# Two-layer kernel on one core: order of VectorE's work in the second FFN half, residual loads along the first pass, and who makes the low parts at the turn of batches

## The diff under test

In the second half VectorE makes the low parts of unit s+2 first and the sums of unit s+3 after them. The residual tiles are loaded one at a time, every second unit from unit 4 on, and GpSimd adds the bias to each of them four units after its load was issued. The bias row is loaded at unit 7. At the turn of the batches VectorE makes all low parts of batch 1, in steps of two tiles, and the sums of activations one tile a step; the steps of the high parts move with them. In the first half ScalarE makes the high part of the activations after the weights' high part and the step's work on PSUM, where it made it ahead of them; this holds for both batches.

```diff
+DVE_SPLITS = [(0, p) for p in (P1, P6, P5, P3)] + [(1, p) for p in PRODUCT_ORDER]
+POOL_SPLITS = [(0, p) for p in (P2, P7, P4)]
+SPLIT_HIGH = {1: (0, P6), 3: (0, P7), 5: (0, P5), 7: (0, P4), 9: (0, P3),
+              100: (1, P1), 102: (1, P2), 108: (1, P6), 114: (1, P7), 116: (1, P5), 118: (1, P4), 120: (1, P3)}
+SPLIT_LOW = {1: (0, P6), 3: (0, P7), 5: (0, P5), 7: (0, P4), 9: (0, P3)}
+
+TURN = {}
+for i, p in enumerate((P1, P2, P6, P7, P5, P4, P3)):
+    step = (101, 103, 109, 115, 117, 119, 121)[i]
+    TURN.update({step: (p, (0, 1)), step + 1: (p, (2, 3))})
+TURN_S3 = 111
+for k in range(KH):
+    TURN.update({105 + k: (None, (k,)), TURN_S3 + k: (None, (k,))})
+ACC_LOADS = {4 + 2 * i + 2 * (i >= ST): divmod(i, ST) for i in range(2 * ST)}
...
-        SPLIT_HIGH = {1: (0, P6), 3: (0, P7), 5: (0, P5), 7: (0, P4), 9: (0, P3),
-                      100: (1, P1), 102: (1, P2), 104: (1, P6), 108: (1, P7), 109: (1, P5), 110: (1, P4), 112: (1, P3)}
-        SPLIT_LOW = {1: (0, P6), 3: (0, P7), 5: (0, P5), 7: (0, P4), 9: (0, P3),
-                     101: (1, P1), 103: (1, P2), 105: (1, P6), 109: (1, P7), 110: (1, P5), 111: (1, P4), 113: (1, P3)}
...
@@ sync: second half @@
-                if u == 3:
-                    sp.wait_ge(sem["f1_done"], B * UNITS)
-                    sp.wait_ge(sem["spilled"], 16 * ST)
-                    for st in range(ST):
-                        sp.dma_start(acc[0][:, st, :], x_mid[0][st]).then_inc(sem["acc_in"], 16)
-                if u == 6:
+                if u in ACC_LOADS:
+                    b, st = ACC_LOADS[u]
+                    if st == 0 and b == 0:
+                        sp.wait_ge(sem["f1_done"], B * UNITS)
+                        sp.wait_ge(sem["spilled"], 16 * ST)
+                    elif st == 0:
+                        sp.wait_ge(sem["spilled1"], 16 * KT)
+                    if ST * b + st >= 4:
+                        sp.wait_ge(sem["bb2_added"], ST * b + st - 3)
+                    sp.dma_start(acc[b][:, st, :], x_mid[b][st]).then_inc(acc_in[st % 4], 16)
+                if u == 7:
...
                     sp.dma_start(bb2_b[:], bb2.partition_broadcast(P)).then_inc(sem["bb2_in"], 16)
-                    sp.wait_ge(sem["spilled1"], 16 * KT)
-                    for st in range(ST):
-                        sp.dma_start(acc[1][:, st, :], x_mid[1][st]).then_inc(sem["acc_in"], 16)
@@ gpsimd: second half @@
-                if 4 <= s < 4 + 2 * ST:
-                    i = s - 4
+                if s - 4 in ACC_LOADS:
+                    b, st = ACC_LOADS[s - 4]
                     pool.wait_ge(sem["h2l_ready"], s + 1)
...
+                    pool.wait_ge(sem["bb2_in"], 16)
+                    pool.wait_ge(acc_in[st % 4], 16 * ((ST * b + st) // 4 + 1))
+                    nc.gpsimd.tensor_tensor(acc[b][:, st, :], acc[b][:, st, :], bb2_b[:], ALU.add)\
                         .then_inc(sem["bb2_added"], 1)
@@ scalar: first half, the same block moved behind the work on PSUM @@
             for s in range(1, B * UNITS + 1):
-                if s in SPLIT_HIGH:
-                    b, p = SPLIT_HIGH[s]
-                    if b == 0 and p in (P4, P3):
-                        act.wait_ge(sem["spilled"], 16 * ST)
-                    high_act(b, p)
                 if s + 2 < B * UNITS:
                     high1(s + 2)
...
+                if s in SPLIT_HIGH:
+                    b, p = SPLIT_HIGH[s]
+                    if b == 0 and p in (P4, P3):
+                        act.wait_ge(sem["spilled"], 16 * ST)
+                    high_act(b, p)
@@ vector: first half @@
-            def low_act(b, p):
-                for k in range(KH):
+            def low_act(b, p, ks=range(KH)):
+                for k in ks:
...
-                if s in (102, 103):
-                    for k in (2 * (s - 102), 2 * (s - 102) + 1):
-                        s1_s2(1, k)
+                if s in TURN:
+                    p, ks = TURN[s]
+                    if p is not None:
+                        low_act(1, p, ks)
+                    elif s < TURN_S3:
+                        s1_s2(1, *ks)
+                    else:
+                        s4_s3(1, *ks)
...
-                if s in (106, 107):
-                    for k in (2 * (s - 106), 2 * (s - 106) + 1):
-                        s4_s3(1, k)
@@ vector: second half @@
             for s in range(UNITS2):
+                if s + 2 < UNITS2:
+                    low2(s + 2)
                 if s + 3 < UNITS2:
                     right_sums(s + 3)
-                if s + 2 < UNITS2:
-                    low2(s + 2)
```

More of the change, by code:

```diff
@@ L198, in build @@
     for n in (
-            "const_in", "tables_in", "spread_in", "l1_in0", "l1_in1", "xr_in", "xr1_in", "bb2_in", "acc_in", "spilled",
+            "const_in", "tables_in", "spread_in", "l1_in0", "l1_in1", "xr_in", "xr1_in", "bb2_in", "spilled",
             "spilled1", "spilled2", "out_done",
@@ L236, in build @@
     wq_in = [nc.alloc_semaphore(f"wq_in{i}") for i in range(2)]
+    acc_in = [nc.alloc_semaphore(f"acc_in{i}") for i in range(4)]
     zr_in = [nc.alloc_semaphore(f"zr_in{i}") for i in range(2)]
@@ L441, in _ @@
                     if u == 12:
-                        sp.wait_ge(sem["fa_lo_dve"], 4 * KH * B)
-                        sp.wait_ge(sem["fa_lo_pool"], 3 * KH * B)
+                        sp.wait_ge(sem["fa_lo_dve"], KH * len(DVE_SPLITS))
                         for q1 in range(2):
@@ L540, in act_source @@
                             P3: (k + KH, 0)}[p])
-        DVE_SPLITS = (P1, P6, P5, P3)
-        POOL_SPLITS = (P2, P7, P4)
         def fa_hi_at(b, p, k):
@@ L548, in fa_lo_at @@
         def fa_lo_at(b, p, k):
-            if p in DVE_SPLITS:
-                return "fa_lo_dve", KH * len(DVE_SPLITS) * b + KH * DVE_SPLITS.index(p) + k + 1
-            return "fa_lo_pool", KH * len(POOL_SPLITS) * b + KH * POOL_SPLITS.index(p) + k + 1
-        SPLIT_HIGH = {1: (0, P6), 3: (0, P7), 5: (0, P5), 7: (0, P4), 9: (0, P3),
-                      100: (1, P1), 102: (1, P2), 104: (1, P6), 108: (1, P7), 109: (1, P5), 110: (1, P4), 112: (1, P3)}
-        SPLIT_LOW = {1: (0, P6), 3: (0, P7), 5: (0, P5), 7: (0, P4), 9: (0, P3),
-                     101: (1, P1), 103: (1, P2), 105: (1, P6), 109: (1, P7), 110: (1, P5), 111: (1, P4), 113: (1, P3)}
+            if (b, p) in DVE_SPLITS:
+                return "fa_lo_dve", KH * DVE_SPLITS.index((b, p)) + k + 1
+            return "fa_lo_pool", KH * POOL_SPLITS.index((b, p)) + k + 1
         @block.gpsimd
@@ L611, in _ @@
             for s in range(1, B * UNITS + 1):
-                if s in SPLIT_LOW and SPLIT_LOW[s][1] in POOL_SPLITS:
+                if s in SPLIT_LOW and SPLIT_LOW[s] in POOL_SPLITS:
                     low_act(*SPLIT_LOW[s])
@@ L823, in _ @@
                         if st == 0:
-                            act.wait_ge(sem["fa_lo_dve"], KH * len(DVE_SPLITS))
-                            act.wait_ge(sem["fa_lo_pool"], KH * len(POOL_SPLITS))
+                            for p1 in (P3, P4):
+                                name, v = fa_lo_at(0, p1, KH - 1)
+                                act.wait_ge(sem[name], v)
                         for k in range(KT):
@@ L1028, in s4_s3 @@
                 dve.wait_ge(sem["fs2_ready"], KH * b + k + 1)
-                dve.wait_ge(sem["fa_lo_pool"], fa_lo_at(b, P2, k)[1])
+                name, v_ = fa_lo_at(b, P2, k)
+                dve.wait_ge(sem[name], v_)
                 nc.vector.tensor_tensor(fn_src(k + KH, 0), fn_src(k + KH, 0), fn_src(k, 0), ALU.subtract)\
@@ L1186, in _ @@
                     nc.vector.tensor_tensor(hk[:, left_], bank, upart[q % 2][:], ALU.add).then_inc(sem["c12_ready"], 1)
-                if s in SPLIT_LOW and SPLIT_LOW[s][1] in DVE_SPLITS:
+                if s in SPLIT_LOW and SPLIT_LOW[s] in DVE_SPLITS:
                     low_act(*SPLIT_LOW[s])
-                if s in (102, 103):
-                    for k in (2 * (s - 102), 2 * (s - 102) + 1):
-                        s1_s2(1, k)
+                if s in TURN:
[6 more added lines that the diff above has]
+                        s4_s3(1, *ks)
                 if s == 2:
```

## The computation

```python
xn = _ln(x, g_ssm, b_ssm)
...
ssm_out = jnp.einsum('btjr,bjrc->btrc', M, xn) + x
fn = _ln(ssm_out, g_ffn, b_ffn).reshape(b, s, d * d)        # 2 x 1024 x 1024
h = jax.nn.gelu(fn @ W1 + bb1, approximate=False)           # W1: 1024 x 4096
y = (h @ W2 + bb2).reshape(b, s, d, d)                      # W2: 4096 x 1024
return ssm_out + y
...
t, p, g = Wt x, Wp x, Wg x      # second layer, per batch
z = Wz y(t, p, g)
return zn + x
```

## The kernel as it stood

| what | before |
|---|---|
| time, median of 3 | 1876.7 us (1876.3 to 1878.59) |
| the profiled execution | 1873.27 us, span 1871.5 us |
| PE busy | 1700.9 us (91%), 7500 matmuls |
| DVE / ACT / POOL busy | 1022.6 / 643.8 / 264.5 us |
| mean granted clock of TensorE | 0.965 |
| share of PE in the chain that ended last | 62%, then DVE 15%, DMA 12% |
| matmuls from 840 to 860 us, clock there | 52, 0.83 |
| TensorE's waits for the low part of the left tile (`hr_l`), 960 to 1510 us | 38.4 us in 20 waits |
| GpSimd's four low parts of P2 at the turn (L568) | 437.09 to 443.57 us |

### Its profile

The page is one execution under the profiler, slowest core; times in us unless marked ns, Lnnn a source line. Parts: engine busy times, 40 slices in busy tenths (PEclk is TensorE's granted clock), DMA queues, the critical chain, the costliest instruction groups (busy, mean ns, idle before and its releaser), DMA issues.

```text
span 1871.5 us, 19615 instructions
## 1 busy us (share of the span) xinstructions
PE 1700.9 (91%) x7500; PEld 1380.7 (74%) x7500; DVE 1022.6 (55%) x1364; ACT 643.8 (34%) x960; POOL 264.5 (14%) x194
## 2 busy tenths in 40 slices
PE   4678999998899999998998889999977899999995
PEld 2467778776678888787877678888755688888884
DVE  4996567858577777654435454435554411441134
ACT  5456553344434343422222223233311211343133
POOL 2431000102100000006100012200000112225222
PEclk9889999999899999999999999999988899999998
DMA  6214336421277676696455556447655411124212
GB/s 241 91 59 168 112 121 191 150 91 45 90 277 258 235 262 233 239 349 220 142 162 171 180 194 197 144 155 253 194 202 182 147 34 46 46 78 152 96 45 90
DMA packets 112444, 296.70 MB, mean 159 GB/s; under 512 B 11488, under 2 KB 28000, under 8 KB 112352
## 3 DMA queue, kind: packets, MB, share of 16 engines
q1 hardware_dynamic: 111824, 295.46, 46.5%
q10 hardware_dynamic: 528, 0.00, 0.0%
HBM read 215.72 MB, written 79.69 MB: 158 GB/s over the span
## 4 chain that ended last, share of the span: by engine, by line
PE 62%; DVE 15%; DMA 12%; issue 4%; ACT 3%; SPq 2%; POOL 0%; DVEq 0%; ACTq 0%; POOLq 0%
PE A L1347 17%; PE A L1349 16%; PE A L1348 16%; DMA wq<-w 11%; PE C L1347 3%; PE C L1348 3%; PE C L1349 3%; SPq L349 2%; DVE wq L1217 2%; DVE w_l L1069 2%; DVE wr_l L1062 1%; DVE st L925 1%; DVE wq L1224 1%; ACT wr_h L674 1%; DVE hs L987 1%
## 5 line engine op out<-in xcount | busy, mean ns | idle before, releaser
L1347 PE MATMUL A<-act_h,wr_h 128*128 128x512 f32 x784 | 313.6, 400 | 27.4 <-ACT upart L805 13.6
L1348 PE MATMUL A<-act_l,wr_h 128*128 128x512 f32 x784 | 309.2, 394 | 0.0
L1349 PE MATMUL A<-act_h,wr_l 128*128 128x512 f32 x784 | 309.1, 394 | 0.0
L1062 DVE TENSOR_TENSOR wr_l<-raw,wr_h 128x512 fp32r<-128x512 f32 x224 | 159.5, 713 | 183.7 <-ACT wr_h L674 182.6
L687 ACT ACTIVATE w_h<-wq 128x512 fp32r<-128x512 f32 x112 | 70.7, 632 | 508.5 <-PE C L1349 292.9
L1347 PE MATMUL A<-w_h,hr_h 128*128 128x512 f32 x448 | 185.5, 414 | 65.6 <-DVE hr_l L1072 44.1
L674 ACT ACTIVATE wr_h<-raw 128x512 fp32r<-128x512 f32 x224 | 140.4, 628 | 225.2 <-PE A L1349 184.3
L1347 PEld LDWEIGHTS A<-act_h,wr_h 128*128 128x128 f32 x784 | 149.5, 191 | 65.4 <-ACT upart L805 16.2
L1348 PE MATMUL A<-w_l,hr_h 128*128 128x512 f32 x448 | 183.3, 409 | 0.0
L1349 PE MATMUL A<-w_h,hr_l 128*128 128x512 f32 x448 | 183.0, 408 | 0.0
L1347 PE MATMUL C<-w_h,hr_h 128*128 128x512 f32 x448 | 175.1, 391 | 0.0
(11 more groups left out here) (189 smaller groups left out, 2583.7 us busy)
## 6 DMA issues: line engine op xcount, KB each, us to landing
h_raw<-left SPq DMA_DIRECT2D x112, 512.0 KB, 4.5
wq<-w SPq DMA_DIRECT2D x224, 256.0 KB, 2.9
raw<-slabs SPq DMA_DIRECT2D x96, 512.0 KB, 3.6
left<-stage SPq DMA_DIRECT2D x64, 512.0 KB, 2.9
a<-left SPq DMA_DIRECT2D x32, 512.0 KB, 7.2
left<-a SPq DMA_DIRECT2D x32, 512.0 KB, 6.6
left<-sa SPq DMA_DIRECT2D x16, 512.0 KB, 2.7
acc<-x_mid SPq DMA_DIRECT2D x16, 512.0 KB, 7.6
```

The costliest lines, as they stand in the source:

```text
L1062: nc.vector.tensor_tensor(wr_l[:, g % RING, :], quad1(q, W_FROM[p]), wr_h[:, g % RING, :].bitcast(F32), ALU.subtract).then_inc(sem["w1l_re ...
L1347: nc.tensor.matmul(dst, hi, rhs_hi, start=first, stop=False, skip_group_check=onto)
L1348: nc.tensor.matmul(dst, hi, rhs_lo, start=False, stop=False, skip_group_check=onto)
L1349: return nc.tensor.matmul(dst, lo, rhs_hi, start=False, stop=last, skip_group_check=onto)
```

## On the chip

Run time went down by 6.1%.

| what | before | after |
|---|---|---|
| time, median of 4 | 1877.64 us (1876.3 to 1879.39) | 1762.55 us (1760.82 to 1763.24) |
| ratio, 95% interval | | 0.9389 [0.937, 0.9407] |
| span of the profiled execution | 1871.5 us | 1759.0 us |
| PE busy | 1700.9 us (91%) | 1662.9 us (95%) |
| mean granted clock of TensorE | 0.965 | 0.983 |

The change took 115.1 us off the median. The windows of the kernel after (columns as in the earlier trace rows) answer to the earlier trace rows by stage: the turn of the batches, the stretch of the residual loads, the pass of P6 (in 960 to 1120), an undisturbed stretch, and the last 160 us of the half, of which 1300 to 1386 us are the three-sum pass.

A forecast was written before the change was run, and what follows sets the result against it. The prediction held that TensorE should be the limit where the change acts but was kept waiting. Its terms, 70 + 15 + 7 + 2 = 94 us won, gave 1783 us, range 1768 to 1808.

The forecast's parts named there:

- The mechanism: Passes with sums: sums wait for a transfer the preceding low part released; low part first lets it overlap a unit; 70 us.
- The rival that transfers themselves would pace these passes: Sum passes: transfers rather than order set the pace; with VectorE holding TensorE 10 us longer, about 1887 us; slower 0.03.
- the deductions: Passes with sums: 12 of 82.4 us given back, a three-sum unit costing VectorE about 5.1 us against 5.4.
- The turn of the batches: At 440 to 500 us: moving twelve low parts from GpSimd to VectorE ends stretching; with later order, 15 of 21.5 us.
- The feared fullness of VectorE: Turn between batches: VectorE, nearly full, holds TensorE 10 us longer; with transfers pacing sum passes, about 1887 us; slower 0.03.
- The residual loads: At 840 to 860 us: spreading the loads of residual tiles, before in one burst, returns 7 of 8.2 us.
- ScalarE's order: At the start: ScalarE's changed order returns about 2 us.
- The four terms: Whole kernel: sum passes 70, turn between batches 15, spread loads of residual tiles 7, ScalarE's start 2; sum 94 us.

## Review

### Why the prediction named the cause and missed the size

**The outcome and its main cause.** The change made the kernel 115.1 us faster (1877.64 to 1762.55 us, ratio 0.9389 [0.937, 0.9407]). The prediction was 1783 us with a range of 1768 to 1808; the time came out 5.5 us below the range. Most of the gain is one exchange of two lines: in the second half VectorE now makes the low parts of unit s+2 before the sums of unit s+3. With this alone undone the kernel took 1851.55 us in one run, 89.0 us more.

**The mechanism, right.** The prediction said that the sums waited for a transfer which the preceding low part had just released, so that two weight buffers worked like one. With the old order and a third weight buffer the kernel took 1761.79 us in one run, as fast as with the new order and two buffers; with the old order and two buffers its chain was transfer, three sums, low part, issue, transfer, 8.1 to 9.6 us a unit where the matmuls need 5.4. So the order pays through the release of the buffer. The rival that transfers themselves would pace these passes fell: at 243 GB/s over the last 160 us TensorE ran 705 matmuls where an undisturbed stretch holds 708.

**The step that failed: the deductions.** The prediction found 82.4 us of lost matmuls in the passes with sums and gave 12 of them back, since a three-sum unit would cost VectorE about 5.1 us, just under TensorE's 5.4. The estimate of the unit was good (4.99 us in the trace, 5.17 with its waits for transfers), and by it nothing had to be given back: VectorE was under the limit, and the little that it waited for transfers (1.7 us in three units of the sixteen) was caught up. The passes won 82.1 us. A margin had been charged as if it were a cost; these 12.1 us are the largest part of the 18.5 us by which the sum fell short.

**The turn of the batches: undersized, with the wrong weight on its causes.** The prediction counted 15 of 21.5 us there and put GpSimd first, whose low parts stretch VectorE's work; it named the later steps only beside it. The turn won 19.9 us in the trace. Four kernels that differ only in the steps and in the engine of the turn took 1762.55 (new steps, VectorE), 1765.97 (new steps, GpSimd), 1776.87 (old steps, VectorE) and 1780.47 us (old steps, GpSimd): the steps are worth 14.3 to 14.5 us and the engine 3.4 to 3.6. What cost time was bunching, on two engines. On VectorE four low parts and four sums of activations and one more sum in a row held up the low part of the next weights for 6.3 us, where a unit lasts 2.7 and the weights were only two units ahead. On ScalarE four high parts of activations (2.2 us) stood ahead of the next weights' high part, and VectorE waited for that, 3.4 us at one place. With the old steps and all low parts on VectorE, TensorE waited 12.8 us around the turn, 8.0 us of it in three waits behind such rows of ScalarE; how the gain of the steps divides between the two engines was not tested. The feared fullness of VectorE is there (19.1 of 20 us busy between 460 and 480 us). Between 440 and 500 us 18 matmuls or some 4 us are still missing: one wait of 2.4 us, for a copy on ScalarE that stood behind a late sum of VectorE, and slower matmuls after it.

**The residual loads: right, a little small.** Predicted 7 us, won 10.2 us in the pass of P1. Some 1.8 us of that are no work of the loads: in the first 7 us of the second half TensorE ran 24 matmuls before (clock 0.76) and 32 after (1.00), behind a wait of 2.2 us in both. With the bursts alone put back the kernel took 1771.89 us, 9.3 us more, in one wait of TensorE of 7.3 us with slower matmuls behind it. The queue had stood for 5.5 us until a store landed, 14.3 us after its issue, with the DMA engines full from the first burst on, and then issued eight 512 KB tiles ahead of the weights and the left tile of the next unit; these weights landed 12.0 us after their issue.

**ScalarE's order: nearly nothing at the start.** Predicted 2 us there, a term that rested on no number; the traces show 0.3, which cannot be told from scatter: the sum that ends this stretch came at 149.0 to 151.0 us in the seven kernels with the new order and at 149.4 us in the one without it. With the turn as before but this order kept, the first half ended 2.2 us earlier than in the kernel before (793.5 against 795.7 us), so by these two traces it is worth about 2 us, around the turn. It was not tried alone against the new steps.

**The sum.** The four terms were 70 + 15 + 7 + 2 = 94 and came out as 82.1 + 19.9 + 10.2 + 0.3 = 112.5 us of span; the median fell by 115.1, since the profiled execution of before ran 4.4 us under its median and that of after 1.7 us. Undone one at a time, order, bursts and the turn's steps with its engines cost 89.0 + 9.3 + 17.9 = 116.2 us, nearly the whole. That the parts do not touch each other is not shown by this: with the order alone undone, in one run, the passes behind that of P1 took 616.2 us, 8.0 more than in the kernel before, and the cause of that is open.

### What to carry to other kernels

When an in-order engine both consumes a buffer and prepares the next, look at what released each instruction's wait: work that frees a buffer goes ahead of work that waits for the refill, and one more buffer does the same if the memory is there. Where an in-order engine feeds each unit of TensorE, spread side work, on every engine that feeds it, so that no step adds more than the lead that the ring gives: with the same work on the same engines, the old grouping took 14.3 us more. When a stage's new cost on the second engine is worked out below the limit of the first, forecast the full recovery and put the doubt into the range, not into the sum.

### What the runs showed of the hardware

The waits themselves were only part of the loss. In the passes with sums TensorE's waits added up to 57.6 us before, but 82.1 us came back. In the kernel before, from 960 to 1510 us (what waited, for what; us in total, times, longest):

```profile
PE A L1347 <- DVE hr_l L1072: 38.4, 20, 3.4
PE A L1347 <- DVE acc L1255: 16.0, 2, 11.4
PE A L1347 <- DVE usum L1255: 3.2, 1, 3.2
```

The rest was slower matmuls: the 575 and 475 matmuls of the two stretches of 160 us kept TensorE busy for 138.9 and 123.5 us, where at the undisturbed 0.226 us each they need 130.1 and 107.5, a difference of 24.8 us. The granted clock was 0.96 over 160 us with the two-sum pass and 0.88 over the 160 us of the three-sum pass, and 1.00 in both after; 0.04 of 138.9 and 0.12 of 123.5 us of busy time make some 20 us of it. How it looks close by: at 796 us of the kernel before TensorE had waited 2.2 us, and its next matmuls started 0.43 us apart for about 3 us, where 0.23 us is usual; that is the lower of its two levels, 1.2 in place of 2.4 GHz. Not every wait did that: in the kernel after the same wait of 2.2 us stands at the same place, at 776 us, and the matmuls behind it started 0.23 us apart, with a granted clock of 1.00 up to 783 us. So short waits in every unit cost their own time, and behind some of them slower matmuls too.

Beside GpSimd's low parts, VectorE's operations on two tensors in SBUF mostly took 1.6 to 1.8 us instead of 0.69, and GpSimd's four took 5.5 to 7.6 us, while a VectorE sum with one operand in PSUM kept its 0.68 us. The Trainium skill, "SBUF — State Buffer", section "SBUF: two separate sides", says that a VectorE operation with two SBUF inputs and a GpSimd operation that reads SBUF take turns at a shared pair of ports, each holding it for the whole instruction; the trace agrees in which operations were stretched. In the whole kernel, giving GpSimd's twelve low parts of the turn to VectorE won only 3.4 to 3.6 us, net of the work that VectorE took over; what the stretching alone cost was not measured.
